# A state-space and mixture-of-experts block on one core: the inverse root of o between the sixth and the seventh gather

## The chip, the cores and the metric

The kernel runs on one core of a Trainium2 chip. The metric is the device time of one execution in microseconds (us); lower is better. The engines are TensorE (PE in the views; PEld is its weight load), VectorE (DVE), ScalarE (ACT), GpSimd (POOL) and SyncE (SP), which issues nearly all plain DMAs. Each has its own instruction queue, worked through strictly in order; semaphores tie them together.

## The reference

A batch of 32 sequences of 256 tokens, 128 features each, goes through two halves, each behind a layer norm that is modulated by a condition:

```python
h = _layernorm(x, axis=-1) * (1 + ca) + sa
x = x + ga * _L0_attn_ref(h, ...)
h = _layernorm(x, axis=-1) * (1 + cb) + sb
x = x + gb * _L0_ffn_ref(h, ...)
```

The first half is a selective state-space layer: an input projection, a causal convolution, and a recurrence over the 256 steps on a state of 128 x 32 numbers for each sequence,

```python
A_bar = jnp.exp(dt_t[:, :, None] * A[None])
state = jnp.clip(state * A_bar + B_bar * x_t[:, :, None], -10.0, 10.0)
y = jnp.einsum('bn,bdn->bd', C_t, state)
...
out = y @ out_w.T + out_b + residual
mu = out.mean(-1, keepdims=True)
var = out.var(-1, keepdims=True)
return ln_g * (out - mu) * jax.lax.rsqrt(var + 1e-05) + ln_beta
```

`out` is the tile o of the kernel, and the `rsqrt` in the last line is the inverse root that the change moves. The second half is a shared expert plus the two best of eight experts for each token.

## The kernel before

The 256 steps are cut into 16 chunks of T = 16 steps; a chunk is 512 tokens, or NT = 4 tiles of 128. The work on a chunk passes through six stages, and the kernel runs rounds c = -2 to 15, in each of which every stage works on another chunk: norm on c + 2, prep on c + 1, scan on c, post (output projection, norm of o, second norm) on c - 1, ffn (routing and experts) on c - 2 and moe (gathering the experts' outputs) on c - 3. So moe is active in the rounds 3 to 15, norm up to round 13 and prep up to round 14. The first ffn round is 2.

A round has sixteen steps k = 0 to 15. Every engine's program is written out by hand as a list of what it does in which step, and this alone sets the order. The backbone is the recurrence. In step k TensorE adds the inputs (`add_inputs`, L1456), reads the previous state out (`read_out`, L1475), does some matrix work of the other stages (the table `WORK`, transposes L1482, experts L1543 and L1586), and turns the decays of step k + 1 into PSUM (`turn_decays`, L1436); the turn waits until the state of step k is clipped. VectorE multiplies the turned decays with the state (`decay_state`, L1052), then does its own work of other stages, then clips the sum of step k into the state (`clip_state`, L1061). Whatever VectorE does between the two stands in front of the clip.

The parts that the change and the prediction speak of:

- VectorE, step 8: `moments` of o (L977, L980), which gives mv2. Step 9: it waits for rstd2 and normalises o (`normalise`, L985, four instructions); step 10: moments of the next x; step 11: it normalises that into h (L985, five instructions); steps 12 and 13 do the same for x2 into h2.
- GpSimd, step 3: eight scatters of routed tokens (L603). Step 5: `h_res` (L613). Step 6, in the moe stage: `gather` of both experts' outputs for each of the four tiles, eight indirect DMAs issued by GpSimd (L554), four for i = 0 and four for i = 1. Step 7: `inverse_root` for o, an addition (L531) and a power (L533). Step 9: an addition to base (L631). Step 10: three tensor instructions that make x2 (L638, L641, L648), the inverse root of the next x (L531, L533), half of the b rows (`b_tile`, L543). Step 11: scale and shift of h (L659, L662), dtx (L669). Step 12: the third root and the other b rows.
- The gathered tiles yg are read by VectorE in steps 14 and 15 (`weigh_first`, L1295; `weigh_second`, L1303).

Of the kernel before, what the change touches and what calls it, by code (L numbers as in the profile page):

```python
# [34 lines left out]
NT = TOK // P  # L35
# [111 lines left out]
def adaln_block(nc, x, in_w, in_b, conv_w, conv_b, a_log, b_w, b_b, c_w, c_b, dt_w, dt_b, out_w, out_b,  # L147
                ln_g, ln_beta, wg, w_ffn, c_t, wmod, out, slots_in, slots_out):
    ctx = ExitStack()
    with ctx:  # L150
# [356 lines left out]
        def _(pool):  # L507
# [20 lines left out]
            def inverse_root(var, ve, rstd, n, mv_done, ve_done, rstd_done, q, per):  # L528

                pool.wait_ge(mv_done, per * (q + 1))  # L530
                nc.gpsimd.tensor_tensor(ve[:, :], var, eps_t[:, 0:1].broadcast_to([P, n]), ALU.add).then_inc(ve_done, 1)  # L531
                pool.wait_ge(ve_done, q + 1)
                nc.gpsimd.tensor_tensor(rstd[:, :], ve[:, :], minus_half[:, 0:1].broadcast_to([P, n]),  # L533
                                        ALU.pow).then_inc(rstd_done, 1)
# [13 lines left out]
                if i == 1:  # L548
                    last.then_inc(rows_done[half], 1)

            def gather(q, i):

                for j in range(NT):
                    nc.gpsimd.indirect_dma_start(  # L554
                        yg[:, i, j, :], None, slots_out[q % 2][:, :],
                        bass.IndirectOffsetOnAxis(ap=place[:, q % 2, i * NT + j:i * NT + j + 1], axis=0))\
                      .then_inc(gathered, 16)

            def body(c):
                norm, prep, scan, post, ffn, moe = (active(s, c) for s in STAGES)  # L560
                later = not isinstance(c, int)
                for k in range(T):
# [3 lines left out]
                    if k == 1 and prep:  # L566

                        q = c + 1
# [46 lines left out]
                    if k == 6 and moe:  # L615

                        q = c - 3
                        pool.wait_ge(yo_stored[0], 32 * (q + 1))
                        pool.wait_ge(yo_stored[1], 32 * (q + 1))
                        if q >= 1:  # L620
                            pool.wait_ge(final_step, 2 * q)
                        gather(q, 0)
                        gather(q, 1)
                    if k == 7 and post:
                        q = c - 1
                        inverse_root(mv2[:, :, 1], ve2, rstd2, NT, mv2_done, ve2_done, rstd2_done, q, NT)
                    if k == 9 and ffn:
                        q = c - 2
                        pool.wait_ge(x2_step, 3 * (q + 1))
                        pool.wait_ge(base_step, 2 * q + 1)  # L630
                        nc.gpsimd.tensor_tensor(base[:, q % 2, :, :], base[:, q % 2, :, :], x2[:, :, :],  # L631
                                                ALU.add).then_inc(base_step, 1)
# [1088 lines left out]
```

## Time and profile before

| | us |
|---|---|
| median of 3 runs | 1241.31 |
| lowest and highest | 1238.6, 1241.8 |
| the profiled execution, its own time | 1244.29 |
| its span in the profile | 1242.6 |
| TensorE busy | 1138.6 (92%) |
| VectorE busy | 1000.9 (81%) |
| ScalarE busy | 814.6 (66%) |
| GpSimd busy | 784.8 (63%) |
| mean granted TensorE clock | 0.988 |

Busy times are shares of the span; register, wait and DMA-issuing instructions of SyncE are not counted. The granted clock is the share of TensorE's full 2.4 GHz that it was given. The chain of waits that ended last is 54% TensorE, 18% GpSimd, 13% VectorE and 10% issue. Times in the rows are microseconds from the start of the span; a timeline row shows the start, the time that the merged instructions took, the engine, the line, what was written from what, the count, and in brackets the engine's idle time before it with what ended that.

### The profile page before, as it was taken

The numbers are of one execution on the slowest core, as the hardware profiler recorded it, in microseconds if no ns is written. First come the engines' busy times: TensorE is split into PE (matmuls) and PEld (weight loads), VectorE is DVE, ScalarE is ACT, GpSimd is POOL, SyncE is SP. The second block draws the span as 40 slices with busy tenths as digits, with TensorE's granted clock in tenths as the row PEclk, the third lists the DMA queues.
The fourth block names the chain that finished last, engine by engine and source line by source line (L and its number), as shares of the span: only waits on it lengthen the run. The fifth ranks groups of instructions, "written<-read, shape, count | busy, mean of one in ns | idle before, by whom it ended". The sixth has DMA issues, their size and how long they took to land.

```text
span 1242.6 us, 36174 instructions
## 1 busy us (share of the span) xinstructions
PE 1138.6 (92%) x13748; PEld 899.2 (72%) x13748; DVE 1000.9 (81%) x2536; ACT 814.6 (66%) x1654; POOL 784.8 (63%) x715
## 2 busy tenths in 40 slices
PE   2398989999999999999999989999999999999998
PEld 1176666878778687878778777877868787777876
DVE  4278889898988889797988879888888989787753
ACT  1674837776777777676667757677776767664432
POOL 2634365678686767677686767867676777636350
PEclk9999989999999999999999989999999999999999
DMA  4000003325143443424243432424443332424600
GB/s 124 18 2 11 2 19 102 111 67 158 51 142 105 135 113 122 114 76 133 71 135 112 133 104 76 147 60 131 118 135 104 124 113 72 126 72 135 184 23 14
DMA packets 129341, 117.83 MB, mean 95 GB/s; under 512 B 13712, under 2 KB 97424, under 8 KB 129168
## 3 DMA queue, kind: packets, MB, share of 16 engines
q1 hardware_dynamic: 120704, 100.14, 26.8%
q0 software_dynamic: 7168, 14.69, 3.8%
q8 instruction: 109, 1.79, 0.6%
q10 hardware_dynamic: 1296, 0.68, 0.3%
q14 instruction: 64, 0.52, 0.1%
HBM read 88.20 MB, written 27.26 MB: 93 GB/s over the span
## 4 chain that ended last, share of the span: by engine, by line
PE 54%; POOL 18%; DVE 13%; issue 10%; ACT 2%; SPq 0%; DMA 0%; DVEq 0%; POOLq 0%; ACTq 0%
PE scan_ps L1436 12%; PE scan_ps L1456 10%; POOL yg L554 7%; POOL slots_in L603 7%; PE up_ps L1586 7%; PE work L1543 7%; PE y_ps L1475 6%; PE work L1482 4%; DVE scan_ps L1052 3%; PE scan_ps L1645 3%; DVE state L1061 2%; PE work L1504 1%; PE scan_ps L1630 1%; PE up_ps L1630 1%; POOL h_res L613 1%
## 5 line engine op out<-in xcount | busy, mean ns | idle before, releaser
L783 ACT ACTIVATE decay<-dt,neg_a 128x256 f32<-128x256 f32 x1024 | 425.2, 498 | 1.1 <-DVE dt L1091 0.5
L1052 DVE TENSOR_TENSOR scan_ps<-scan_ps,state 128x512 f32<-128x512 f32 x512 | 332.5, 693 | 62.7 <-PE scan_ps L1436 59.9
L1061 DVE TENSOR_SCALAR state<-scan_ps 128x512 f32<-128x512 f32 x512 | 328.8, 683 | 66.7 <-PE scan_ps L1456 64.0
L1436 PE MATMUL scan_ps<-ident,decay 128*128 128x128 f32 x2048 | 300.9, 285 | 47.4 <-DVE state L1061 39.6
L1436 PEld LDWEIGHTS scan_ps<-ident,decay 128*128 128x128 f32 x2048 | 227.3, 143 | 105.9 <-DVE state L1061 81.9
L1456 PEld LDWEIGHTS scan_ps<-dtx_tok,b_rows 32*128 32x128 f32 x4096 | 168.6, 187 | 82.3 <-DVE scan_ps L1052 59.7
L1456 PE MATMUL scan_ps<-dtx_tok,b_rows 32*128 32x128 f32 x4096 | 220.2, 298 | 8.6 <-DVE scan_ps L1052 8.5
L1475 PE MATMUL y_ps<-state,c_diag 128*32 128x128 f32 x4096 | 165.5, 279 | 0.0
L603 POOL DMA_INDIRECT slots_in<-h,place x112 | 111.2, 993 | 69.1 <-issue 43.9
L795 ACT ACTIVATE hid<-up_ps 128x512 f32<-128x512 f32 (+1 forms) x140 | 77.7, 575 | 86.2 <-PE up_ps L1586 64.1
L543 POOL TENSOR_TENSOR b_rows<-b_tok,row_mask 128x1024 f32<-128x1024 f32 x64 | 121.4, 1909 | 18.7 <-PE scan_ps L1456 18.7
L554 POOL DMA_INDIRECT yg<-slots_out,place x112 | 106.7, 953 | 39.4 <-issue 33.3
L1475 PEld LDWEIGHTS y_ps<-state,c_diag 128*32 128x32 f32 x4096 | 96.6, 109 | 31.0 <-issue 0.5
L1586 PE MATMUL up_ps<-xg_t,w_batch 128*128 128x128 f32 x840 | 110.7, 287 | 0.4 <-issue 0.3
L1586 PEld LDWEIGHTS up_ps<-xg_t,w_batch 128*128 128x128 f32 x840 | 105.0, 203 | 3.3 <-issue 3.2
L1543 PE MATMUL work<-w_batch,hid 128*128 128x128 f32 x840 | 105.3, 278 | 0.0
L1543 PEld LDWEIGHTS work<-w_batch,hid 128*128 128x128 f32 x840 | 98.1, 192 | 1.6 <-issue 0.2
L803 ACT ACTIVATE xg_t<-work 128x512 f32<-128x512 f32 (+1 forms) x56 | 31.9, 571 | 100.3 <-PE work L1482 71.7
L690 POOL TENSOR_TENSOR yg<-yg,gate_b 128x512 f32<-128x512 f32 x13 | 16.7, 1281 | 81.1 <-DVE yg L1303 81.1
L769 ACT ACT_TABLE_LOAD x52 | 66.7, 1283 | 0.9
L586 POOL TENSOR_TENSOR cv<-cv,scratch 128x512 f32<-128x512 f32 x48 | 61.0, 1271 | 3.8
L531 POOL TENSOR_TENSOR ve<-mv,eps_t 128x4 f32<-128x4 f32 (+1 forms) x48 | 9.8, 203 | 74.4 <-DVE mv L980 63.8
(188 smaller groups left out, 1548.7 us busy)
## 6 DMA issues: line engine op xcount, KB each, us to landing
w_batch<-in_w_ffn SPq DMA_DIRECT2D x210, 256.0 KB
xg<-slots_in SPq DMA_DIRECT2D x42, 256.0 KB
slots_out<-yo SPq DMA_DIRECT2D x42, 256.0 KB, 3.2
x_in<-in_x SPq DMA_DIRECT2D x64, 64.0 KB, 2.3
x_res<-in_x SPq DMA_DIRECT2D x64, 64.0 KB, 3.2
out_y<-base SPq DMA_DIRECT2D x64, 64.0 KB, 1.8
xg<-slots_in SPq DMA_DIRECT2D x14, 192.0 KB
slots_out<-yo SPq DMA_DIRECT2D x14, 192.0 KB, 2.1
```

The source lines that it names most:

```text
L543: last = nc.gpsimd.tensor_tensor(b_rows[:, j, :, :, :], b_tok[:, j, :].unsqueeze(1).unsqueeze(3).broadcast_to([P, ROWS // BQ, N, BQ]), row ...
L554: nc.gpsimd.indirect_dma_start(yg[:, i, j, :], None, slots_out[q % 2][:, :], bass.IndirectOffsetOnAxis(ap=place[:, q % 2, i * NT + j:i * N ...
L603: nc.gpsimd.indirect_dma_start(slots_in[q % 2][:, :], bass.IndirectOffsetOnAxis(ap=place[:, q % 2, i * NT + j:i * NT + j + 1], axis=0), h2 ...
L783: nc.scalar.activation(decay[:, groups, n, :], dt[:, q % 2, tokens].rearrange("p (g b) -> p g b", b=BQ), ACT.Exp, scale=neg_a[:, n:n + 1]) ...
L795: nc.scalar.activation(hid[:, n % HBUF, f, 0:width], up_ps[f][:, 0:width], ACT.Gelu).then_inc(gelu_done[f], 1)
L1052: nc.vector.tensor_tensor(half_of(i), half_of(i), rows_of_state(k + 1, i), ALU.mult).then_inc(decayed, 1)
L1061: nc.vector.tensor_scalar(rows_of_state(k, i), half_of(i), -CLIP, CLIP, ALU.max, ALU.min).then_inc(state_done, 1)
L1436: last = nc.tensor.matmul(scan_ps[:, g // 2, g % 2 * D:(g % 2 + 1) * D], decay[:, at // BQ, :, :].rearrange("p n b -> p (n b)"), ident[:, ...
L1456: last = nc.tensor.matmul(scan_ps[:, g // 2, g % 2 * D:(g % 2 + 1) * D], b_rows[strip, j, at // BQ, :, :].rearrange("p n b -> p (n b)"), d ...
L1475: last = nc.tensor.matmul(y_ps[rows(tile), k // SPT, :], blocks[:, at:at + NB], state[:, k % 2, g * D:(g + 1) * D], start=(place == 0), st ...
L1543: last = nc.tensor.matmul(work[:, u * D:(u + 1) * D], hid[:, n % HBUF, f, u * P:(u + 1) * P], w[:, F + f * D:F + (f + 1) * D], start=(f == ...
L1586: last = nc.tensor.matmul(up_ps[f][:, u * P:(u + 1) * P], w_batch[:, m % 2, u, f * P:(f + 1) * P], xg_t[:, u * P:(u + 1) * P], start=True, ...
```

## The change

`gather` takes the tiles as an argument. In step 6 the moe stage issues the four gathers for i = 0 and two of those for i = 1; the inverse root of o stays in step 7; the last two gathers are issued in step 8. In the tail behind the last round nothing changes, nor does any other engine's program.

```diff
-            def gather(q, i):
-
-                for j in range(NT):
+            def gather(q, i, tiles=range(NT)):
+
+                for j in tiles:
...
                         gather(q, 0)
-                        gather(q, 1)
+                        gather(q, 1, range(0, NT // 2))
                     if k == 7 and post:
                         q = c - 1
                         inverse_root(mv2[:, :, 1], ve2, rstd2, NT, mv2_done, ve2_done, rstd2_done, q, NT)
+                    if k == 8 and moe:
+                        gather(c - 3, 1, range(NT // 2, NT))
                     if k == 9 and ffn:
```

On GpSimd, in a moe round, from the gathers to the b rows (ve and rstd are the two instructions of an inverse root, of o with 4 columns and of x with 5; base, o and x are the tiles of steps 9 and 10). Before:

```order
L554 DMA yg<-slots_out,place 128x128 x8
L531 TENSOR_TENSOR ve<-mv,eps_t 128x4
L533 TENSOR_TENSOR rstd<-ve,minus_half 128x4
L631 TENSOR_TENSOR base<-base,x 128x512
L638 TENSOR_TENSOR o<-o,gate_g 128x512
L641 TENSOR_TENSOR o<-o,gate_beta 128x512
L648 TENSOR_TENSOR x<-o,x_res 128x512
L531 TENSOR_TENSOR ve<-mv,eps_t 128x5
L533 TENSOR_TENSOR rstd<-ve,minus_half 128x5
L543 TENSOR_TENSOR b_rows<-b_tok,row_mask 128x1024
```

The same place with the change (the lines behind the edit are numbered two higher):

```order
L554 DMA yg<-slots_out,place 128x128 x6
L531 TENSOR_TENSOR ve<-mv,eps_t 128x4
L533 TENSOR_TENSOR rstd<-ve,minus_half 128x4
L554 DMA yg<-slots_out,place 128x128 x2
L633 TENSOR_TENSOR base<-base,x 128x512
L640 TENSOR_TENSOR o<-o,gate_g 128x512
L643 TENSOR_TENSOR o<-o,gate_beta 128x512
L650 TENSOR_TENSOR x<-o,x_res 128x512
L531 TENSOR_TENSOR ve<-mv,eps_t 128x5
L533 TENSOR_TENSOR rstd<-ve,minus_half 128x5
L543 TENSOR_TENSOR b_rows<-b_tok,row_mask 128x1024
```

The two instructions of the root of o moved ahead of two gathers; everything else stands as it stood.

On VectorE, the steps 9 to 11 of the same round, before (with the change they are the same):

```order
L1052 TENSOR_TENSOR scan_ps<-scan_ps,state 128x2x256 x2
L985 TENSOR_SCALAR o<-o,mv,rstd 128x128 x4
L1061 TENSOR_SCALAR state<-scan_ps 128x512 x2
L1052 TENSOR_TENSOR scan_ps<-scan_ps,state 128x2x256 x2
L977 BN_STATS bn<-x_in 128x6 x5
L980 BN_AGGR mv<-bn 128x2 x5
L1061 TENSOR_SCALAR state<-scan_ps 128x512 x2
L1033 SCALAR_TENSOR_TENSOR c_diag<-work,c_b_col,group_mask 128x64x4
L1052 TENSOR_TENSOR scan_ps<-scan_ps,state 128x2x256 x2
L985 TENSOR_SCALAR h<-x_in,mv,rstd 128x128 x5
```

The first L985 is what waits for the moved root; nothing of VectorE moved.

## Rows read from the trace of the kernel before

**Rows 1.** The page, its first part: busy us, share, instructions.

```profile
PE 1138.6 (92%) x13748; PEld 899.2 (72%) x13748; DVE 1000.9 (81%) x2536; ACT 814.6 (66%) x1654; POOL 784.8 (63%) x715
```

**Rows 2.** Waits of VectorE: who for whom, us in total, times, longest us.

```profile
DVE o L985 <- POOL rstd L533: 26.8, 14, 3.3
```

**Rows 3.** Timeline of GpSimd in round 12: start, us, and idle before in brackets.

```profile
923.28 0.94 POOL L554 DMA_INDIRECT yg<-slots_out,place  x1 [0.30 <-issue]
...
925.77 0.94 POOL L554 DMA_INDIRECT yg<-slots_out,place  x1 [0.30 <-issue]
...
927.02 1.05 POOL L533 TENSOR_TENSOR rstd<-ve,minus_half 128x4 f32<-128x4 f32 x1
928.06 1.27 POOL L631 TENSOR_TENSOR base<-base,x 128x512 f32<-128x512 f32 x1
...
935.82 1.90 POOL L543 TENSOR_TENSOR b_rows<-b_tok,row_mask 128x1024 f32<-128x1024 f32 x1
```

**Rows 4.** Timeline of VectorE in round 12.

```profile
922.37 0.38 DVE L980 BATCH_NORM_AGGREGATE mv<-bn 128x2 f32<-128x6 f32 x4
...
928.11 2.08 DVE L985 TENSOR_SCALAR o<-o,mv,rstd 128x128 f32<-128x128 f32 x4 [1.83 <-POOL rstd L533]
...
937.43 1.41 DVE L985 TENSOR_SCALAR h<-x_in,mv,rstd 128x128 f32<-128x128 f32 x5
```

**Rows 5.** Timeline of TensorE in round 12.

```profile
928.50 0.66 PE L1482 MATMUL work<-ident,xg 128*128 128x128 f32 x4
930.84 1.25 PE L1436 MATMUL scan_ps<-ident,decay 128*128 128x128 f32 x8 [1.68 <-DVE state L1061]
...
933.81 0.74 PE L1456 MATMUL scan_ps<-dtx_tok,b_rows 32*128 32x128 f32 x16
...
940.08 1.04 PE L1436 MATMUL scan_ps<-ident,decay 128*128 128x128 f32 x8
```

**Rows 6.** Timeline of TensorE in round 2, which has no gathers.

```profile
222.37 0.66 PE L1482 MATMUL work<-ident,xg 128*128 128x128 f32 x4
...
225.70 0.74 PE L1456 MATMUL scan_ps<-dtx_tok,b_rows 32*128 32x128 f32 x16
```

**Rows 7.** Stretches: us, busy (x) by engine, granted clock, DMA share, GB/s.

```profile
646.00:647.00 1.00, 1.00 (x7) 1.00 (x6) 0.70 (x2) 0.00 (x0) 1.00 (x1) 0.50 0.05 16
...
718.00:726.00 8.00, 7.58 (x61) 6.93 (x62) 5.01 (x17) 2.72 (x4) 6.92 (x6) 0.60 0.01 2
```

**Rows 8.** Timeline of TensorE in round 6 and in round 9.

```profile
499.96 0.66 PE L1482 MATMUL work<-ident,xg 128*128 128x128 f32 x4
...
506.77 0.74 PE L1456 MATMUL scan_ps<-dtx_tok,b_rows 32*128 32x128 f32 x16
...
714.64 0.66 PE L1482 MATMUL work<-ident,xg 128*128 128x128 f32 x4
...
723.74 0.99 PE L1456 MATMUL scan_ps<-dtx_tok,b_rows 32*128 32x128 f32 x16
```

**Rows 9.** Timeline of GpSimd in round 9, the second gather.

```profile
705.86 0.96 POOL L554 DMA_INDIRECT yg<-slots_out,place  x1 [2.09 <-issue]
```

**Rows 10.** Timeline of VectorE in round 2, step 9.

```profile
220.06 1.10 DVE L985 TENSOR_SCALAR o<-o,mv,rstd 128x128 f32<-128x128 f32 x4
221.89 1.29 DVE L1061 TENSOR_SCALAR state<-scan_ps 128x512 f32<-128x512 f32 x2 [0.73 <-PE scan_ps L1456]
```

**Rows 11.** Timeline of all engines in round 1, step 11.

```profile
160.72 1.91 POOL L543 TENSOR_TENSOR b_rows<-b_tok,row_mask 128x1024 f32<-128x1024 f32 x1
...
161.90 1.84 DVE L985 TENSOR_SCALAR h<-x_in,mv,rstd 128x128 f32<-128x128 f32 x5
...
164.40 0.60 PE L1436 MATMUL scan_ps<-ident,decay 128*128 128x128 f32 x2 [1.06 <-DVE state L1061]
```

**Rows 12.** Timeline of all engines in round 9, the last scatter.

```profile
700.07 0.42 DVE L1091 TENSOR_SCALAR dt<-scratch 128x512 f32<-128x512 f32 x1
700.16 1.15 POOL L603 DMA_INDIRECT slots_in<-h,place  x1 [0.30 <-issue]
```

## The prediction, made before the change was run

> **What bounds the kernel now.** I read the page's busy shares first: TensorE is busy for 92% of the span [rows 1], so the time is TensorE's work plus its few gaps. Of the waits by engine one bears on the lines of the change [rows 2]: VectorE stood 26.8 us, 14 times, in front of its normalise of o (L985), behind the power on GpSimd (rstd, L533). Then I followed one round in the timelines, the one with c = 12. GpSimd issues its sixth gather at 923.28, the eighth at 925.77, and then takes the root, whose power runs from 927.02 to 928.07 [rows 3]. VectorE had the last moments of o ready at 922.37 + 0.38 = 922.75, ended its decay of step 9 at 926.28, and sat idle 1.83 us before it could normalise o at 928.11 [rows 4]. Its clip of step 9 stands behind that in its queue, and TensorE's turn of step 10 behind the clip: TensorE idles 1.68 us in front of 930.84 [rows 5]. This repeats in the 13 rounds that gather (c = 3 to 15).
>
> The round c = 2 gathers nothing and shows the same steps without the wait. From the turn of slots (L1482) in step 9 to the inputs of step 10 (L1456) it takes 225.70 - 222.37 = 3.33 us [rows 6]; in round 12 it takes 933.81 - 928.50 = 5.31 [rows 5].
>
> **The clock.** After some of these gaps TensorE also ran slower: in 646 to 647, behind the gap of round 8, the granted clock was 0.50, which is 1.2 in place of 2.4 GHz, and behind that of round 9 it was 0.60 on average over 8 us [rows 7]. Round 6 has such a fall too, and there L1482 to L1456 takes 506.77 - 499.96 = 6.81 us, 1.5 more than in round 12 [rows 8]. So a gap costs itself, and at times a slow stretch behind it.
>
> **What the change removes.** Measured from L1482 to L1456 as above, against 3.33: seven rounds without a fall of the clock (c = 3 to 5 and 10 to 13; 5.05 to 5.33, one of them that of [rows 5]) lose 13.3 us together; four with a fall (c = 6, 7, 8, 14; 6.81 to 6.96, the first of them [rows 8]) lose 14.3; round 9, where one gather stood idle for 2.09 before its issue in place of the usual 0.30 [rows 9], takes 723.74 - 714.64 = 9.10 [rows 8] and loses 5.8; the last round loses 1.2. That is 34.6 us, the most that can be had.
>
> Does the root come early enough? It moves ahead of two gathers, which stand 923.28 to 925.77 for two, so 1.25 us apart [rows 3]: 2.5 us earlier. The moments are there at 922.75, before the sixth gather ends at 924.22, so GpSimd doesn't wait for them: no new wait. The power then ends at about 925.6, VectorE wants it at 926.28. Covered with 0.7 us to spare; in round 9, whose wait is the longest, 3.3 [rows 2], it would be late by 0.8, and the 0.73 us that VectorE waits for TensorE between normalise and clip once the power is on time [rows 10] covers that.
>
> What else moves: VectorE's normalise of o drops from 2.08 us to about 1.1. Now its first instruction stands behind the add L631, which starts at 928.06 and lasts 1.27 [rows 3, 4]; in round 2, where nothing is beside it, all four take 1.10 [rows 10]. It ends at about 927.4, and from there the clip waits for TensorE, as in round 2. The gathers seven and eight land some 1.3 us later; their weighing is in step 14, far behind, and costs nothing. SP's queue and the weights' DMAs have the same order.
>
> **What is late next.** GpSimd does the same work in another order, so its add L631 still starts at about 928.0, while TensorE is 2.0 us earlier from there on. L638 no longer waits for VectorE, since o is ready; that idle time of 0.94 goes, so everything up to the tile of b rows moves earlier by 0.96 and no more: from 935.82 to 934.86, ending at 936.76 [rows 3]. VectorE's normalise of h (L985, 937.43) comes earlier by 1.98: 935.45 [rows 4]. That is in the middle of the b rows. What this costs is in the trace, in round 1: b rows from 160.72 to 162.63, the normalise from 161.90 for 1.84 (it ends 1.11 behind the b rows), TensorE's turn at 164.40, 0.66 behind that, after 1.06 idle [rows 11]. Here: b rows to 936.76, normalise to 937.87, turn of step 12 at 938.53 in place of 940.08 - 1.98 = 938.10 [rows 5]. It gives back 0.4 us in each of the ten rounds 3 to 8 and 10 to 13, some 0.2 less in three of them where GpSimd was earlier (0.6 in all), and in round 9, where GpSimd is another 1.45 later, 1.9. Rounds 14 and 15 have no such normalise. Sum 4.0 - 0.6 + 1.9 = 5.3 us. Gaps of 0.4 us I take to leave the clock alone, as an assumption: all behind which it fell were over 1 us.
>
> The normalise of o now runs beside gathers. No row shows that pair. Its nearest: a clamp of VectorE (L1091, 0.42 us, SBUF to SBUF) started 0.09 before a scatter's issue, which then took 1.15 where its neighbours take 0.96, and was not held itself [rows 12]. I take that 0.19 for each of 11 rounds, 2.1 us. The ends: nothing, and the whole 1.1 us of the normalise. By the Trainium skill (SBUF — State Buffer, "Who interferes with whom") a VectorE instruction in a two-port mode and GpSimd block each other for a whole instruction, descriptors of gathers included; the 1.27 us of L631 agree with that, the 0.19 beside the scatter is less than it.
>
> **The sum.** The profiled execution took 1244.3 us (span 1242.6). 1244.3 - 34.6 + 5.3 + 2.1 = 1217.1. It stands 3.0 above the median of the runs shown, 1241.3; since the clock falls that an execution draws at random (1.5 us each) are what the change removes, I make no deduction for that, and forecast 1217.
>
> **Rivals.**
> 1. Nothing is given back: the normalise of h isn't held by the b rows, or its delay is taken up by slack, and gathers are not stretched. 1244.3 - 34.6 = 1209.7. Against it stands round 1 [rows 11]; for it, that 0.4 us is near the size of small waits. Chance 0.14.
> 2. GpSimd is held for the whole normalise of o. b rows then end 1.1 us later in 11 rounds: 12.1 us in place of 2.1, 1227; the gap before step 12 would be 1.5 us, near those after which the clock now falls in 5 of 12, and with 5 such falls of 1.5 it is 1234. Against it stands the scatter [rows 12]. It is what the Trainium skill (SBUF — State Buffer, "Who interferes with whom") would have two such instructions do. Chance 0.11.
> 3. Slower: each of the two gathers behind the power pays the idle time that one gather paid in round 9, 2.09 in place of 0.30 [rows 9], 3.6 us for two. The b rows and so the turn of step 12 come 3.6 later in 11 rounds, 39.4 us, and behind gaps of 4 us the clock falls in all of them (17.6 us): 1244.3 - 34.6 + 5.3 + 39.4 + 17.6 = 1272. It decides from a delay of 2.7 us a round if the clock holds, from 1.1 if it always falls. Against it: the first gather behind a tensor instruction in every round is issued normally. Chance 0.04.
> 4. No difference (within 0.3%, 3.7 us, about what a measurement of this kernel can tell): GpSimd's later steps give all of it back, by a delay of some 2.5 us a round, or the root turns out to wait for the moments; the 1.5 us by which these are early speaks against. Chance 0.03.
>
> **The numbers.** My forecast has 0.68; with its unknown (0 to 0.4 us of stretched gathers, a clock fall or two elsewhere) it spans 1213 to 1221. The range goes down to rival 1 and up to the near end of rival 2: 1209 to 1227. Faster 0.93, same 0.03, slower 0.04.
>
> **What would show it.** In the profile of the changed kernel: VectorE's wait for the power (26.8 us, 14 times) all but gone, save the one in the tail, where no gather moves; the normalise of o near 1.1; TensorE's gap before step 10 gone and the distance L1482 to L1456 near 3.3 in all 13 rounds; the granted clock 1.00 there; gathers seven and eight within 0.2 of 0.94; a new gap of about 0.4 before the turn of step 12, with VectorE's normalise of h near 2.4 us. It is wrong if that new gap is far from 0.4, if the clock falls elsewhere, or if another part of a round grows.

## The result, and the profile after

Four executions of the changed kernel took 1218.82 us in the median (1216.57 to 1220.28); four of the kernel before, beside them on the same chip, 1239.95 (1238.29 to 1241.80). The ratio is 0.9828, with a 95% interval of 0.9804 to 0.9851: faster by 1.7%. The profiled execution took 1218.42 us by its own time, with a span of 1216.7 and a mean granted clock of 0.995 (0.988 before).

The page's first part, to be read against [rows 1]:

```profile
PE 1130.1 (93%) x13748; PEld 890.7 (73%) x13748; DVE 1003.5 (82%) x2536; ACT 814.8 (67%) x1654; POOL 786.2 (65%) x715
```

TensorE is busy 8.5 us less for the same 13748 matmuls, since fewer of them ran at the lower clock. Waits of VectorE for a power on GpSimd (line numbers are two higher than before), and of TensorE's turn for the clip: us in total, times, longest us.

```profile
DVE o L987 <- POOL rstd L533: 3.7, 2, 3.0
DVE h L987 <- POOL rstd L533: 3.4, 4, 1.2
PE scan_ps L1438 <- DVE state L1063: 23.2, 55, 1.6
```

Of the 26.8 us in 14 waits [rows 2] there are 3.7 in two: 3.0 in the tail, where nothing was changed, and 0.71 in round 9. Round 12 in the timelines, first GpSimd, from the sixth gather to the scale of h:

```profile
905.45 0.94 POOL L554 DMA_INDIRECT yg<-slots_out,place  x1 [0.30 <-issue]
...
906.70 1.05 POOL L533 TENSOR_TENSOR rstd<-ve,minus_half 128x4 f32<-128x4 f32 x1
907.94 1.00 POOL L554 DMA_INDIRECT yg<-slots_out,place  x1 [0.19 <-issue]
909.25 1.04 POOL L554 DMA_INDIRECT yg<-slots_out,place  x1 [0.30 <-issue]
910.32 1.28 POOL L633 TENSOR_TENSOR base<-base,x 128x512 f32<-128x512 f32 x1
...
916.95 1.90 POOL L543 TENSOR_TENSOR b_rows<-b_tok,row_mask 128x1024 f32<-128x1024 f32 x1
920.04 1.55 POOL L661 TENSOR_TENSOR h<-h,scale_a 128x640 f32<-128x640 f32 x1 [1.19 <-DVE h L987]
```

VectorE in the same round:

```profile
908.35 1.11 DVE L987 TENSOR_SCALAR o<-o,mv,rstd 128x128 f32<-128x128 f32 x4
910.18 1.29 DVE L1063 TENSOR_SCALAR state<-scan_ps 128x512 f32<-128x512 f32 x2 [0.73 <-PE scan_ps L1458]
...
917.62 2.35 DVE L987 TENSOR_SCALAR h<-x_in,mv,rstd 128x128 f32<-128x128 f32 x5
```

TensorE in the same round:

```profile
910.67 0.66 PE L1484 MATMUL work<-ident,xg 128*128 128x128 f32 x4
...
913.99 0.74 PE L1458 MATMUL scan_ps<-dtx_tok,b_rows 32*128 32x128 f32 x16
...
920.61 1.25 PE L1438 MATMUL scan_ps<-ident,decay 128*128 128x128 f32 x8 [0.19 <-DVE state L1063]
```

The power ends at 907.75, VectorE's normalise of o starts at 908.35 without waiting and takes 1.11 us in place of 2.08 [rows 4], and the clip behind it waits 0.73 us for TensorE, just as in round 2 [rows 10]. From L1484 to L1458 it is 913.99 - 910.67 = 3.32 us in place of 5.31 [rows 5]. What the prediction had as given back is there too: the normalise of h starts at 917.62, in the middle of the b rows (916.95 to 918.85), takes 2.35 us in place of 1.41, and the turn of step 12 stands behind it. Relative to L1484 it comes at 920.61 - 910.67 = 9.94 us. Round 2 has 9.60: some 0.35 is given back here, and 0.48 by the turn of step 14, since the next normalise (into h2) runs beside the second b rows, 1.38 us in place of 1.10. The prediction had no term for that second loss.

Stretches of the trace, the same columns as [rows 7]: us, busy by engine, granted clock, DMA share, GB/s. The first is the place in round 8 that stood at 0.50 before (3.2 us behind L1484 of step 9), the second the place in round 9 that stood at 0.60 (3 to 11 us behind it).

```profile
638.40:639.40 1.00, 1.00 (x26) 0.78 (x28) 0.75 (x7) 0.77 (x2) 0.92 (x2) 1.00 0.00 0
707.00:715.00 8.00, 6.71 (x98) 5.50 (x96) 7.07 (x18) 5.92 (x12) 6.57 (x7) 1.00 0.24 74
```

**Where the time went.** I cut both profiled executions at L1484 (before, L1482) of step 9:

| stretch | before | after | difference |
|---|---|---|---|
| start to step 9 of round 3 | 290.3 | 293.2 | +2.8 |
| from there to step 9 of round 15 | 849.1 | 820.9 | -28.2 |
| rest | 103.2 | 102.6 | -0.5 |

The middle row is the gain. The first row isn't the change: up to round 2 the program is the same, and TensorE's granted clock fell there at other places (in 100 to 120 us it was 1.00 before and is 0.83 after, for one). The last row holds the last round, where 1.2 us were to be had and 0.5 came.

### The profile page after: what moved, and what is told of

It reads as the page before. It is cut to its first block, busy times and chain, and to the rows that moved or that the text cites. A ratio compares the mean times of both kernels' runs of the same rounds, so it can differ in the third digit from the quotient of the medians.

```text
span 1216.7 us, 36174 instructions
## 1 busy us (share of the span) xinstructions
PE 1130.1 (93%) x13748; PEld 890.7 (73%) x13748; DVE 1003.5 (82%) x2536; ACT 814.8 (67%) x1654; POOL 786.2 (65%) x715
## 4 chain that ended last, share of the span: by engine, by line
PE 69%; DVE 18%; issue 6%; POOL 3%; ACT 2%; SPq 0%; DVEq 0%; DMA 0%; POOLq 0%; ACTq 0%
PE scan_ps L1438 18%; PE scan_ps L1458 12%; PE up_ps L1588 8%; PE y_ps L1477 8%; PE work L1545 7%; PE work L1484 5%; DVE state L1063 4%; DVE scan_ps L1054 3%; PE scan_ps L1647 3%; DVE h L987 2%; PE work L1506 1%; PE scan_ps L1632 1%; PE up_ps L1632 1%; DVE hot L1234 1%; PE work L1516 1%
## 5 line engine op out<-in xcount | busy, mean ns | idle before, releaser
L1458 PEld LDWEIGHTS scan_ps<-dtx_tok,b_rows 32*128 32x128 f32 x4096 | 168.2, 186 | 81.7 <-DVE scan_ps L1054 59.2
L1458 PE MATMUL scan_ps<-dtx_tok,b_rows 32*128 32x128 f32 x4096 | 219.8, 297 | 8.3 <-DVE scan_ps L1054 8.2
L1588 PE MATMUL up_ps<-xg_t,w_batch 128*128 128x128 f32 x840 | 105.1, 278 | 0.1
L1588 PEld LDWEIGHTS up_ps<-xg_t,w_batch 128*128 128x128 f32 x840 | 98.1, 192 | 3.2 <-issue 2.5
L533 POOL TENSOR_TENSOR rstd<-ve,minus_half 128x4 f32<-128x4 f32 (+1 forms) x48 | 52.0, 1083 | 3.8
```

Of the source, the lines that this page charges most:

```text
L1458: last = nc.tensor.matmul(scan_ps[:, g // 2, g % 2 * D:(g % 2 + 1) * D], b_rows[strip, j, at // BQ, :, :].rearrange("p n b -> p (n b)"), d ...
L1588: last = nc.tensor.matmul(up_ps[f][:, u * P:(u + 1) * P], w_batch[:, m % 2, u, f * P:(f + 1) * P], xg_t[:, u * P:(u + 1) * P], start=True, ...
```

## The experiments

The question that the profile leaves is why some normalises beside GpSimd are held and others aren't, since that decides what a place for the root is worth. **Theory A**, from the prediction: the path gets what the wait held, and gives back what the b rows hold. Its rivals stand in each expectation. "Relative to L1484" below always means that line (or L1482) in step 9 of a typical round; there the rounds without wait or hold have the turns of the steps 10, 12 and 14 at 0.49, 9.60 and 18.43 us, and take 67.95 us from one to the next. Each median has the kernel before beside it on the same chip; in the three groups of runs that one took 1244.07, 1242.96 and 1242.08, in the last 1242.47.

### The pair of gathers behind the first b rows

```diff
-                    if k == 8 and moe:
+                    if k == 10 and moe:
                         gather(c - 3, 1, range(NT // 2, NT))
```

(placed behind `b_tile(0, 0, c + 1)`, GpSimd's last work of step 10.)

> The changed kernel with gathers seven and eight behind the first tile of b rows (step 10) in place of behind the root. Theory A (what is given back comes from GpSimd's whole list of work after the root): b rows end before VectorE's normalise of h, which is 1.4 again in place of 2.36, and the gap before the turn of step 12 goes; but the two gathers, 2.3 us, then run into the scale of h, which starts as late as now, so the later loss (second normalise of h2 held, step 14) stays or grows: 1217 to 1220. Theory B (only the b rows holding the normalise of h costs): 0.5 us a round in ten rounds and 1.9 in round 9 come back: 1213. In both the addition L631 comes right behind the root and may hold the last instructions of the normalise of o, at most up to the clip's own wait.

Measured: 1213.96 us (1212.23 to 1214.95), ratio 0.9753 [0.9726, 0.9779]. Timeline of GpSimd in round 12:

```profile
913.63 1.91 POOL L543 TENSOR_TENSOR b_rows<-b_tok,row_mask 128x1024 f32<-128x1024 f32 x1
915.71 1.08 POOL L554 DMA_INDIRECT yg<-slots_out,place  x1 [0.17 <-issue]
917.09 0.97 POOL L554 DMA_INDIRECT yg<-slots_out,place  x1 [0.30 <-issue]
...
923.78 1.90 POOL L543 TENSOR_TENSOR b_rows<-b_tok,row_mask 128x1024 f32<-128x1024 f32 x1
```

And of VectorE:

```profile
915.16 1.64 DVE L987 TENSOR_SCALAR h<-x_in,mv,rstd 128x128 f32<-128x128 f32 x5
...
924.15 2.38 DVE L987 TENSOR_SCALAR h<-x,mv,rstd 128x128 f32<-128x128 f32 x4
```

The first b rows now end at 915.54, only 0.38 us into the normalise of h, which takes 1.64; the turn of step 12 is at 9.60, with nothing given back. But the gathers push the second b rows back, and they hold the next normalise (924.15, 2.38 us). The turn of step 14 comes at 18.97, so 0.54 is given back two steps later, and the stretch from round 3 to round 15 takes 820.88 us, the same as with the change (820.91). The collision has moved, not gone. The normalise of o is held too, as the expectation had allowed: it takes 1.56 us in round 12, with the add directly behind the root, and the clip's own wait takes that up, so that the turn of step 10 stays at 0.49. Only in round 9, where the root is 1.23 us late, it comes 1.2 later. The median is 4.9 us below that of the changed kernel all the same: the number is theory B's, the rounds show theory A's loss two steps later. Between the profiled executions the difference of 3.5 us lies in the start (2.7), where the programs are the same, and in the last round and the tail (0.7), where the turn of step 10 is at 0.49 in place of 1.09; so most of it isn't the edit's, as far as these two show.

### The pair behind the second b rows

```diff
-                    if k == 8 and moe:
+                    if k == 12 and moe:
                         gather(c - 3, 1, range(NT // 2, NT))
```

(placed behind `b_tile(0, 1, c + 1)`.)

> The changed kernel with gathers seven and eight behind the second tile of b rows (step 12), where GpSimd waits for the normalised h2. Theory: GpSimd's list after the root is what held VectorE twice a round (normalise of h, normalise of h2); with the pair out of it the scale of h starts at 8.4 to 8.5 us behind L1482 in place of 9.4, the second b rows end before the normalise of h2 (1.1 in place of 2.37 in the kernel with the pair behind the first b rows), turns of step 12 and 14 at 9.6 and 18.4: 0.5 us a round below that kernel (1214): 1208 to 1210. Against it: scale and shift of h2 come 1.2 us later and may be wanted (turn of h2, step 14), and the first weighing in step 14 may wait for gathers that land late: then 1214 or more.

Measured: 1212.53 us (1210.17 to 1213.35), ratio 0.9757 [0.9728, 0.9786]. The turns stand at 0.49, 9.60 and 18.43 in all rounds from 4 to 14 but the ninth, the normalises of h and of h2 take 1.49 and 1.11, and the best rounds take 67.93 us: both of these holds are gone. The normalise of o takes 1.2 to 1.5 here, held by the add behind the root, which costs nothing but in round 9 (1.0 us at the turn of step 10). The stretch from round 3 to round 15 takes 817.47, which is 3.4 less than with the change. It stayed 2.5 us above the expectation, and the next pair of runs shows part of why.

### Both once more, side by side

The changed kernel and the version with the pair behind the second b rows, unaltered, five executions each on one chip.

> The changed kernel once more, unaltered, on the same chip as the version with the pair behind the second b tile, to see how far the two stand apart side by side. Theory A (what the profiled rounds show is the whole difference: 0.47 us in each of ten rounds from the give-back at step 12, and some 0.6 in the last round from the held normalise): 5 to 5.5 us above the other kernel of this job, so 1217 to 1219 if that one takes 1212.5 again. Rival (the 6.3 us between the medians of the two is partly the chip and the start of the kernel): 2 to 4 us above the other.

> The gathers 7 and 8 behind the second b tile, once more, unaltered. Both theories: 1211 to 1214. Theory A has it 5 to 5.5 us below the changed kernel of this job, the rival 2 to 4 us.

Measured: 1217.45 us (1216.44 to 1219.59), ratio 0.9799 [0.9775, 0.9823], and 1213.40 (1211.55 to 1216.82), ratio 0.9765 [0.9738, 0.9792]. They are 4.05 us apart, between what the two theories gave. The two profiled executions differ by 1.7 us only: 1.6 in the rounds 3 to 15, 0.8 in the last round and the tail, and 0.6 the other way in the start. The profile of the second shows a loss that neither of these expectations named, though that of the version's first run had allowed for it. VectorE in round 6, in the step that weighs the gathered rows:

```profile
519.69 0.69 DVE L1297 TENSOR_TENSOR yg<-yg,shares 128x512 f32<-128x512 f32 x1 [0.95 <-DMA yg<-slots_out,place]
```

And GpSimd, the eighth gather of that round:

```profile
514.70 0.95 POOL L554 DMA_INDIRECT yg<-slots_out,place  x1 [0.30 <-issue]
```

The issue ends at 515.65 and the weighing starts at 519.69, 4.04 us later, after 0.95 of waiting for the landing. VectorE waits like this in six rounds of this execution (2.8 us; the body took 819.37) and in three of the first one (1.1 us, 817.47). So the pair stands a little too late there. The prediction's "the gathers land later and cost nothing" is right for the 1.3 us of the change (no such wait in the rounds), but this version's last gather stands 20 us later than before. A place between the two, with one gather behind the first b rows and one behind the second, wasn't tried.

### The root behind the seventh gather

```diff
-                        gather(q, 1, range(0, NT // 2))
+                        gather(q, 1, range(0, 3))
...
-                        gather(c - 3, 1, range(NT // 2, NT))
+                        gather(c - 3, 1, range(3, NT))
```

> The changed kernel with the root of o between the seventh and the eighth gather, 1.25 us later. Theory: the root was 0.6 us early and the clip behind the normalise has 0.7 us of its own wait for TensorE, so 1.25 us later costs nothing: VectorE waits 0.6 for the root, normalise 1.1 to 1.2, no gap before the turn of step 10 except in round 9, time within 2 us of the changed kernel (1219). Rival: every 1.25 us of the root costs TensorE as much in 13 rounds: 1235.

Measured: 1230.95 us (1230.18 to 1232.67), ratio 0.9898 [0.9871, 0.9925]; 12 us above the 1219 that theory A gave. The timeline of VectorE in round 12:

```profile
916.72 2.89 DVE L987 TENSOR_SCALAR o<-o,mv,rstd 128x128 f32<-128x128 f32 x4 [0.58 <-POOL rstd L533]
```

GpSimd beside it:

```profile
916.87 1.06 POOL L554 DMA_INDIRECT yg<-slots_out,place  x1 [0.19 <-issue]
917.97 1.28 POOL L633 TENSOR_TENSOR base<-base,x 128x512 f32<-128x512 f32 x1
```

The four instructions of that normalise one by one, as the view of the line gives them: ns least, median, most.

```profile
L987 DVE TENSOR_SCALAR o<-o,mv,rstd x4: 333/344/2111, 916.7 to 919.3; 128x128 f32<-128x128 f32 x4
```

The root was 0.58 us late, as reckoned. What had not been reckoned is that one instruction of the normalise then took 2.11 us. It began 0.37 us into the eighth gather, and ended when the add behind the gather ended, at 919.25. The turn of step 10 came at 1.91 in place of 0.49.

### The same, with the add out of the way

Two edits to the kernel before. Alone, the add to base moved from step 9 into step 10, behind the first two of the three instructions that make x2 (the product and the sum, which wait for the normalise):

```diff
-                    if k == 9 and ffn:
-                        q = c - 2
-                        pool.wait_ge(x2_step, 3 * (q + 1))
-                        pool.wait_ge(base_step, 2 * q + 1)
-                        nc.gpsimd.tensor_tensor(base[:, q % 2, :, :], base[:, q % 2, :, :], x2[:, :, :],
-                                                ALU.add).then_inc(base_step, 1)
...
                                                     ALU.add).then_inc(x2_step, 1)
+                            if ffn:
+                                pool.wait_ge(base_step, 2 * (c - 2) + 1)
+                                nc.gpsimd.tensor_tensor(base[:, (c - 2) % 2, :, :], base[:, (c - 2) % 2, :, :],
+                                                        x2[:, :, :], ALU.add).then_inc(base_step, 1)
```

> The kernel before, with only the addition to base (L631) moved from in front of GpSimd's work on o to behind its second instruction; the root of o stays behind eight gathers. Theory: of the 2.1 us by which TensorE's turn of step 10 was late, 0.97 was not the late root but the addition, which held the first instruction of VectorE's normalise (2.08 in place of 1.10). Then the normalise is 1.1 here though VectorE still waits 1.83 for the root; TensorE's gap before the turn of step 10 falls from 1.68 to about 0.7, b rows hold the normalise of h and give back 0.4; net 0.6 us in ten rounds, 1 us in three, some 9 us, and the falls of the clock behind these gaps go as well: 1227 to 1231. Rival: only the root's lateness matters: gap unchanged at 1.68, 1240.

And the same together with the root behind the seventh gather:

> The root of o between the seventh and the eighth gather, and the addition to base behind GpSimd's second instruction on o. With the root there and the addition right behind the eighth gather, the third instruction of VectorE's normalise stood 2.1 us, to the addition's end, and the kernel took 1231. Theory: the 12 us between that and the changed kernel are this hold alone, and the root 1.25 us later costs nothing: normalise 1.1 to 1.2, turn of step 10 at 0.5 to 0.6 behind L1482, 1217 to 1221. Rival: the later root costs by itself: 1228 or more.

Measured: the add alone 1231.73 us (1230.42 to 1232.93), ratio 0.9897 [0.987, 0.9923]. The root is as late as before, the normalise of o takes 1.11 in place of 2.08 and the turn of step 10 comes at 1.39 in place of 2.34: the hold by the add was 0.95 us of the gap, the wait the rest, as expected. The time is 0.7 us above the expected 1227 to 1231: the b rows give back more than reckoned (the turn of step 12 is at 11.24, only 0.34 earlier than before), and behind the gap of 2.37 us in round 9 the clock still fell. With the root behind the seventh gather it is 1218.54 (1216.98 to 1219.88), ratio 0.9811 [0.9781, 0.984], as fast as the change within the noise. VectorE in round 12:

```profile
909.79 1.25 DVE L985 TENSOR_SCALAR o<-o,mv,rstd 128x128 f32<-128x128 f32 x4 [0.58 <-POOL rstd L533]
```

GpSimd beside it:

```profile
909.95 1.06 POOL L554 DMA_INDIRECT yg<-slots_out,place  x1 [0.19 <-issue]
911.13 1.28 POOL L634 TENSOR_TENSOR o<-o,gate_g 128x512 f32<-128x512 f32 x1
```

The same 0.58 us late, beside the same gather, and 1.25 us in place of 2.89; the turn of step 10 is at 0.49. What stands behind the gather here waits for the normalise itself and so cannot hold it. With this pair of kernels the hold through the following add is shown, and with it most of the loss of the kernel before this one. The later root costs a little by itself: the b rows come later, the turn of step 12 is at 10.15 in place of 9.96, and the stretch from round 3 to round 15 is 2.7 us longer than with the change (823.60 against 820.91; 834.51 with the add in its old place). The last round, which isn't held here, gives 0.7 of that back.

### The eighth gather alone behind the b rows

```diff
-                        gather(c - 3, 1, range(NT // 2, NT))
+                        gather(c - 3, 1, range(2, 3))
...
+                    if k == 10 and moe:
+                        gather(c - 3, 1, range(3, NT))
```

> The changed kernel with only the eighth gather moved behind the first tile of b rows, into the 1.2 us in which GpSimd waits for the normalised h. Theory A: b rows end 1.3 us earlier, the normalise of h is about 1.4, the gather fits the idle time, the scale of h starts 0.9 us earlier against TensorE: the 0.5 us a round come back, less up to 0.3 a round if the addition L631 now holds the last instruction of the normalise of o: 1213 to 1217. Rival (the 0.5 us a round is not from GpSimd being late): 1219.

Measured: 1222.39 us (1218.67 to 1223.6), ratio 0.9828 [0.9802, 0.9854]. Missed, by the same mechanism: the root is ready in time, but the add now stands behind the seventh gather (907.15 for 1.01, then the add from 908.19 to 909.47), and the normalise of o takes 2.83 us in place of 1.11. One instruction, which began 0.35 us into the gather, takes 2.06 us, to the end of the add. The turn of step 10 comes at 1.17, and that of step 14 at 19.24 in place of 18.93. A gather behind another gather had shielded the normalise in the changed kernel.

### The root behind the fourth gather

```diff
                         gather(q, 0)
-                        gather(q, 1, range(0, NT // 2))
...
-                        gather(c - 3, 1, range(NT // 2, NT))
+                        gather(c - 3, 1)
```

> The changed kernel with the root of o between the fourth and the fifth gather, 2.5 us earlier. Theory: the moments of o are ready 1.5 us before the sixth gather's end, so 1.0 us after the fourth's: GpSimd stands 1.0 us in front of the root and everything behind it is 1.0 us later, b rows hold the normalise of h by so much more: 1 us in ten rounds, 1228 to 1231. Rival: GpSimd's lateness is not what sets the end: 1219.

Measured: 1227.27 us (1226.09 to 1229.26), ratio 0.9897 [0.985, 0.9945]. GpSimd in round 12:

```profile
911.37 0.20 POOL L531 TENSOR_TENSOR ve<-mv,eps_t 128x4 f32<-128x4 f32 x1 [1.09 <-DVE mv L981]
```

The moments are not ready, GpSimd stands 1.09 us, and all that comes behind is later by 1.0: the turn of step 12 is at 10.98 in place of 9.96, the normalise of h takes 2.96. The median is 0.7 us below the expected 1228, and the mechanism is the expected one. So earlier is worse too: the place has an edge on either side.

### The root behind the add

```diff
-                    if k == 7 and post:
+                    if k == 9 and post:
                         q = c - 1
                         inverse_root(mv2[:, :, 1], ve2, rstd2, NT, mv2_done, ve2_done, rstd2_done, q, NT)
```

(from the kernel before, placed behind the add of step 9.)

> The kernel before with the root of o behind the addition to base as well, 1.27 us later still. Theory: VectorE's wait grows from 1.83 to 3.1, but the addition no longer holds the normalise (1.1 in place of 2.08), so the turn of step 10 comes only 0.3 later than before, 4 us in all, and up to 6 more by falls of the clock: 1242 to 1252. Rival: what counts is the time of the root: 1.27 in 13 rounds, 1257 or more.

Measured: 1258.89 us (1256.56 to 1260.34), ratio 1.0131 [1.01, 1.0162]; slower than before, and beyond the expected 1252. The rival's number, 1257 or more, was met, but not by its mechanism. TensorE in round 12:

```profile
943.76 1.54 PE L1436 MATMUL scan_ps<-ident,decay 128*128 128x128 f32 x8 [1.95 <-DVE state L1061]
945.10 3.34 PE L1586 MATMUL up_ps<-xg_t,w_batch 128*128 128x128 f32 x16
948.36 0.74 PE L1456 MATMUL scan_ps<-dtx_tok,b_rows 32*128 32x128 f32 x16
```

The 6 us behind the gap, in two rounds:

```profile
510.80:516.80 6.00, 6.00 (x57) 5.28 (x56) 3.99 (x15) 2.25 (x3) 5.18 (x6) 0.72 0.01 1
944.20:950.20 6.00, 6.00 (x57) 5.31 (x56) 3.99 (x15) 2.31 (x3) 5.34 (x6) 0.72 0.01 3
```

The turn of step 10 is at 2.61, 0.27 later than before, as the theory had it and not 1.27 as the rival did. But sixteen matmuls of L1586 take 3.34 us where the change has 2.03 for them, the granted clock is 0.72 over 6 us, and the turn of step 11 is 1.9 later than in a round of before without a fall (8.95 against 7.09). This happens in all rounds from 3 to 14, behind gaps of 1.67 to 1.96 us (3.37 in round 9); before, behind gaps of 1.41 to 1.71, it happened in four of eleven, and in round 9 behind 3.12. The gap grew by 0.27 us, and the fall went from some rounds to all. One of them, round 5, had a gap of 1.67 here, the size of those before: so the length of this one gap isn't all that decides it. With the root behind the seventh gather, round 9 has a longer gap at the same place, and no fall behind it:

```profile
711.76 1.25 PE L1438 MATMUL scan_ps<-ident,decay 128*128 128x128 f32 x8 [2.45 <-DVE state L1063]
```

The 6 us behind that gap:

```profile
712.00:718.00 6.00, 6.00 (x72) 5.28 (x71) 5.52 (x18) 3.72 (x7) 5.61 (x6) 1.00 0.01 3
```

### The b rows in two halves

The first b rows of the changed kernel are written by two instructions of 512 columns each in place of one of 1024:

```diff
-                last = nc.gpsimd.tensor_tensor(
-                    b_rows[:, j, :, :, :],
+                parts = 2 if half == 0 and i == 0 else 1
+                wide = ROWS // BQ // parts
+                for a in range(0, ROWS // BQ, wide):
+                    last = nc.gpsimd.tensor_tensor(
+                        b_rows[:, j, a:a + wide, :, :],
```

> The changed kernel with the first tile of b rows written by two instructions of half the width (the second of the two starts 0.3 us after VectorE wants to normalise h). Theory A, a hold lasts for one GpSimd instruction: the normalise of h gets in between the two and takes at most 1.9 in place of 2.36, the gap before the turn of step 12 goes, 1214 to 1217. Theory B, a hold goes on through GpSimd instructions that stand back to back (as from the eighth gather through the addition): 2.4 and 1219 to 1220.

Measured: 1215.96 us (1215.36 to 1216.79), ratio 0.979 [0.9762, 0.9818]. The normalise of h takes 2.25 us in place of 2.36 and the turn of step 12 comes at 9.86 in place of 9.96, so the cut gives 0.1 us a round, no more: the stretch from round 3 to round 15 takes 820.51 us in place of 820.91. The median lies in theory A's range, but the rounds explain little of the 2.9 us by which it is below the changed kernel's: of the 1.9 us between the two profiled executions 0.4 lie in the rounds 3 to 15 and 1.5 in the start, which differs by up to 3 us between the profiled executions of this case. The first instruction of that normalise in round 12 (ns least, median, most):

```profile
L990 DVE TENSOR_SCALAR h<-x_in,mv,rstd x1: 474/474/474, 915.9 to 915.9; 128x128 f32<-128x128 f32 x1
```

And all five:

```profile
L990 DVE TENSOR_SCALAR h<-x_in,mv,rstd x5: 334/334/1083, 915.9 to 917.8; 128x128 f32<-128x128 f32 x5
```

GpSimd beside them:

```profile
915.27 2.04 POOL L546 TENSOR_TENSOR b_rows<-b_tok,row_mask 128x512 f32<-128x512 f32 x2
```

The first instruction took 0.47 us and ended with the first half (916.3), where with one wide instruction it took 1.32. The second began at 916.31 and stood 1.08 us, to the end of the second half. So a hold does not go on through these two halves: theory B's mechanism is not what happens. Theory A's is, but only one instruction of the normalise gets in between, and the next is held anew.

### Three gathers more in round 3

One gather of round 9 stood idle before its issue in every kernel so far (2.02 us with the change, 2.09 in [rows 9], 1.85 to 2.55 in the others). It is the second gather of round 9 and the 114th indirect DMA of the program. The edit adds three gathers in round 3, into tiles that are written again later, and a wait for their landing in front of the gathers for i = 1:

```diff
+                        if q == 0:
+                            for n in range(1, NT):
+                                nc.gpsimd.indirect_dma_start(
+                                    yg[:, 1, n, :], None, slots_out[0][:, :],
+                                    bass.IndirectOffsetOnAxis(ap=place[:, 0, 0:1], axis=0)).then_inc(spared, 16)
                         gather(q, 0)
```

> The changed kernel with three further indirect DMAs in round 3 (a gather of the first tile's rows into three tiles that are gathered again later). In both kernels the 114th indirect DMA of GpSimd stands idle 2.0 to 2.1 us before its issue, the second gather of round 9. Theory: it goes by the count of indirect DMAs, and the idle time moves to the seventh scatter of round 9, again the 114th. Rival: it goes by place or time and stays with the second gather of round 9. Total 3 to 8 us above the changed kernel from the DMAs themselves and their landing.

Measured, one execution: 1220.34 us, 1.5 above the changed kernel's median and below the expected 3 to 8; against the changed kernel's profile the stretch from round 3 to round 15 is 4.5 us longer (825.38) and the start 2.6 shorter. GpSimd in round 10:

```profile
765.54 0.95 POOL L555 DMA_INDIRECT yg<-slots_out,place  x1 [1.46 <-issue]
766.80 0.94 POOL L555 DMA_INDIRECT yg<-slots_out,place  x1 [0.30 <-issue]
```

The idle time left round 9 and came up at the 133rd indirect DMA, again the second gather of its round, but in round 10, with 1.46 us. Both theories missed. So it follows neither the place in the program nor a plain count of such DMAs. What sets it stays open.

## Why the prediction was right, and where it wasn't

The forecast of 1217 us lies 1.8 below the measured median, and errors of both signs and one draw of chance had to cancel to bring it so near.

**The wait and the clock falls** (34.6 us). Right but for one term. The distance L1484 to L1458 is 3.33 us in all rounds from 3 to 14, where it lost 33.4 of the 34.6 before; no fall of the clock is left there. Round 9 is covered as reckoned: the root is 0.71 us late, and the 0.73 us of slack takes it up. That was near its edge: in the later profile of the same kernel one gather came 2.42 us late, the root with it 1.13, and the turn of step 10 stood at 0.67 in place of 0.49. The four rounds with a fall and round 9 made 20.1 of the 34.6 us, and a count of idle time alone would have missed half of that.

**The last round** (1.2 us). This is the step that failed. It recovered 0.5. The instructions of the normalise of o there, ns least, median, most:

```profile
L987 DVE TENSOR_SCALAR o<-o,mv,rstd x4: 333/353/1937, 1111.7 to 1114.2; 128x128 f32<-128x128 f32 x4
```

GpSimd beside it:

```profile
1111.86 0.98 POOL L554 DMA_INDIRECT yg<-slots_out,place  x1 [0.30 <-issue]
1112.86 1.27 POOL L633 TENSOR_TENSOR base<-base,x 128x512 f32<-128x512 f32 x1
```

And TensorE's turn behind it:

```profile
1115.14 1.25 PE L1438 MATMUL scan_ps<-ident,decay 128*128 128x128 f32 x8 [0.43 <-DVE state L1063]
```

The scan is 0.8 us later against the gathers there (the eighth starts 2.20 us ahead of L1484, in round 12 1.42), so the normalise meets the eighth gather and the add behind it, and is held until the add ends (1114.13). I had the root early enough and took the rest for free: the forecast has no hold of the normalise of o in any round. The experiments on the root's place show what that costs where it happens in every round: 12 us between the two medians (1230.95 and 1218.54), 11 by their ratios to the kernel before.

**The normalise of o beside gathers** (bounds 0 and 1.1 us; taken 0.19). Right in a typical round: it takes 1.11 us, in round 12 the four instructions 339 to 371 ns each, and the two gathers 1.00 and 1.04 in place of 0.94, so 0.16 together. The reason I gave was too simple, though. By the Trainium skill (SBUF — State Buffer, "Who interferes with whom") whichever of the two starts first has the shared ports for its whole instruction. With that, rival 2 would have had the time of 1227 to 1234; beside two gathers in a row the trace differs from the rule (0.06 and 0.10 us), and beside a gather with an add right behind it the hold of 2.11 us is longer than either instruction of GpSimd.

**What is given back** (5.3 and 2.1, so 7.4 us). The mechanism at step 12 is right, its size too large, and a second loss was left out. Before the turn of step 12 the ten typical rounds lose 0.12 to 0.38 us each, 3.1 together, and round 9 loses 1.7: 4.9 in place of 7.4. The b rows begin 916.95 - 910.67 = 6.28 us behind L1484 in round 12, where the forecast, its 0.19 included, comes to 6.55. Between there and the turn of step 14 each of these eleven rounds loses another 0.14, 1.5 together, by the held normalise of h2, for which the sum had no term. That makes 6.4, 1.0 less than forecast, by two errors of opposite sign. The hold by the b rows is there in all ten (2.12 to 2.38 us, forecast 2.4); round 14, which has no such normalise, loses nothing. That so small a gap would leave the clock alone, which I had assumed, is so in all of them. Round 9 has its late gather, 2.02 us idle before its issue, as in [rows 9]:

```profile
695.09 0.96 POOL L554 DMA_INDIRECT yg<-slots_out,place  x1 [2.02 <-issue]
```

And the turn of step 12 that pays for it:

```profile
715.29 1.25 PE L1438 MATMUL scan_ps<-ident,decay 128*128 128x128 f32 x8 [1.58 <-DVE state L1063]
```

**The sum.** From round 3 to 15 I had 33.4 - 7.4 = 26.0 us; the profile has 28.2. Of the difference 1.0 is the point above, and about 1.1 are small waits elsewhere in the rounds that went too: with 67.95 us for a round and 66.59 for the last interval (from round 14, which has no norm of x, as it stands with the change) as the measure, the stretch lost 35.0 us before where L1482 to L1456 explains 33.4, and loses 6.9 now, of which 6.4 are explained. Against that stand the 0.7 of the last round and 2.8 us in the start, where the program is the same and which no term of the forecast covers. 1217.1 - 2.2 + 0.7 + 2.8 = 1218.4, the profiled execution's own time.

**What stays open.** The start varied between profiled executions from 289.9 to 293.2 us, though up to round 2 nearly all of these programs are the same (291.9 and 293.2 for the changed kernel itself), and I did not find what draws the falls there. The changed kernel read 1218.82 in one group of runs and 1217.45 in another; the version with the pair behind the first b rows is 3.5 to 4.9 below that in its own group, where the rounds and the tail explain 0.7. Side by side only the pair behind the second b rows was measured, and that is faster by 4 us. It has the lowest median, 1212.53 and 1213.40 us, some 2.4% below the kernel before; the pair behind the first b rows, at 1213.96 and a ratio of 0.9753 against 0.9757 and 0.9765, cannot be told from it.

## What to carry to other kernels

Work of a helper engine that the critical path waits for has a window, bounded by when its input is ready (the root two gathers earlier cost 8 us) and by when its output is wanted; put it inside, and put what nobody waits for soon behind everything that is. Then look at what stands on the helper beside the path's next instruction: a wait that is gone lets that instruction meet another neighbour, and the neighbour behind that one, and here one add behind a gather was worth 11 to 12 us. Where the busiest engine's clock falls behind some gaps, take a gap's price from rounds with a fall and without one apart, and give the falls a wide range: in the kernel with a quarter of a microsecond more of gap, a fall in some rounds became one in all, and in another a gap of 2.45 us had none.

## What the hardware showed that I had not expected

- **A hold that spans two instructions.** An instruction of VectorE (0.34 us alone) that began 0.35 to 0.43 us into a gather with the add of GpSimd directly behind took 2.11, 2.06 and 1.94 us in three kernels (in round 12 of two, in the last round of the changed one), to the end of the add each time. With a gather behind the gather, or an instruction that waits for VectorE, it took at most 0.48. How the two engines come to hold each other that way was not taken apart further.
- **The clock does not go by the length of one gap.** TensorE's granted clock fell in four of the eleven rounds with gaps of 1.41 to 1.71 us before step 10, and in all eleven of the kernel in which these were 1.67 to 1.96. It did not fall behind the gap of 1.58 us that round 9 of the changed kernel has before step 12, nor behind one of 2.45 before step 10 in the kernel with the root behind the seventh gather. What besides the gap decides it stays open.
- **One gather of round 9 is issued about 2 us late** (1.85 to 2.55), in all kernels but the one with three gathers more, where another one is. Its cause stays open.
